# First stage, weight statistics, quantizing and output-weight loads placed anew; feed-forward turns, block ends and last norm reordered

### Which function is being tuned?

```python
x = x + layernorm(attn(layernorm(x), Wq, bq, Wk, bk, Wv, bv, Wo, bo))
x = x + layernorm(ffn(layernorm(x), w_up, w_down))

def ffn(y, w_up, w_down):
    h = bitlinear(y, w_up)            # 2048 -> 4096
    h = square(relu(h))
    return bitlinear(h, w_down)       # 4096 -> 2048

def bitlinear(x, w):
    sx = 127 / max(abs(x), axis=-1);  xq = clip(round(x * sx), -127, 127) / sx
    s = mean(abs(w));                 wq = clip(round(w / s), -1, 1) * s
    return xq @ wq.T
```

### Which lines change?

In the first stage VectorE and ScalarE copy the first two turned tiles out before they take the statistics of the third and fourth; the scaling of the biases moves behind these copies, a first logarithm is run early on ScalarE, and x tiles 1, 2, 3 each wait for one piece of the V weights (before: tiles 2 and 3 for all four), tile 4 for the K and tile 5 for the Q weights. Sixteen of the 128 statistics units move into the last three steps of this stage; the rest, and the quantizing, are spread over the heads by weights per slot instead of evenly. The sixteen loads of the output weights get slots of their own. In the output stage the turns of the first block go to tiles 3, 6, 9, 12. The last tile's attention norm and residual move behind the first products of the feed-forward. In each block the copy of the fifth turn (item 4) and one square move. The scaling of the last norm moves from VectorE to ScalarE, and the last output tile is added and stored in two halves. The diff, cut to its core:

```diff
 Q2_TR_AT = {(54, 1): 0, (56, 0): 1, (56, 1): 2, (57, 1): 3, (58, 0): 4, (60, 0): 5, (61, 1): 6, (62, 0): 7}
-Q2_DVE_AT = {(53, 0): 0, (55, 0): 1, (55, 2): 2, (56, 0): 3, (57, 1): 4, (59, 2): 5, (60, 1): 6, (61, 1): 7}
+Q2_DVE_AT = {(53, 0): 0, (55, 0): 1, (55, 2): 2, (56, 0): 3, (56, 1): 4, (59, 2): 5, (60, 1): 6, (61, 1): 7}
 Q2_ACT_AT = {(53, 0): 0, (55, 0): 1, (55, 2): 2, (57, 0): 4, (60, 1): 6, (62, 0): 7}
 Q2_BOTH = (3, 5)
-Q2_CORR_AT = {(56, 1): 0, (60, 2): 1}
+Q2_CORR_AT = {(56, 0): 0, (60, 2): 1}
...
 SQ_AT[49, 9] = [(3, 1)]
-SQ_AT[50, 9] = [(3, 0)]
+SQ_AT[51, 0] = [(3, 0)]
 SQ_AT[57, 1] = [(3, 2), (3, 3)]
 FIN_ORDER = (1, 3, 0, 2)
 FIN_AT = {83: (1,)}
 FIN_LATER_AT = {3: (3, 0), 13: (2,)}
-FIN_LAST_AT = {81: (1,), 82: (3,), 83: (0, 2)}
+FIN_LAST_AT = {81: (1,), 83: (3, 0, 2)}
...
 TOT_AT = 5 * NU + 3
 QZ_FROM = TOT_AT + 3
-Q1_AT = (6, 8, 10, 12)
-Q1_SUMS = {10: 0, 14: 1}
+Q1_AT = (3, 6, 9, 12)
+Q1_SUMS = {9: 0, 14: 1}
 VST = 130
+WO_AT = tuple(12 * NU + x for x in (8, 12, 16, 20, 24, 28, 32, 36, 41, 44, 48, 52, 56, 58, 61, 63))
 WV_AT = (0, 3, 5, 8)
 O_TR_AT = {14: 0, 15: 1, 16: 2, 17: 3}
 K_END = ((1, 2, 4, 5), (1, 3, 5, 7))
...
     return 1 if hd >= 12 else 0
 
 
-STAT_AT = [j for j in range(ST_SLOTS) if j % NU not in LAST]
-QUANT_AT = [j for j in range(QZ_FROM, 14 * NU - 4) if j % NU not in LAST]
-
-
-def spread(slots, count, j):
-
-    if j not in slots:
+EARLY = {13: 5, 14: 5, 15: 6}
+N_EARLY = sum(EARLY.values())
+
+
+def stat_weight(j):
+    hd, i = divmod(j, NU)
+    if i in LAST:
+        return 0.0
+    return 0.5 if hd in (0, 4) and i < 10 else 1.0
+
+
+def quant_weight(j):
+    hd, i = divmod(j, NU)
+    if i in LAST:
+        return 0.0
+    return 0.5 if hd == 8 and i < 10 else 0.7 if hd >= 12 else 1.0
+
+
+def spread(first, last, weight, count, j):
+
+    if not first <= j < last:
         return range(0)
-    k = slots.index(j)
-    return range(count * k // len(slots), count * (k + 1) // len(slots))
+    total = sum(weight(x) for x in range(first, last))
+    done = sum(weight(x) for x in range(first, j))
+    return range(int(count * done / total + 0.001), int(count * (done + weight(j)) / total + 0.001))
 
 
 def stat_range(j):
-    return spread(STAT_AT, NWU, j)
+    r = spread(0, ST_SLOTS, stat_weight, NWU - N_EARLY, j)
+    return range(N_EARLY + r.start, N_EARLY + r.stop) if len(r) else r
+
+
+def early_range(t):
+    a = sum(EARLY[x] for x in EARLY if x < t)
+    return range(a, a + EARLY.get(t, 0))
 
 
 def quant_range(j):
-    return spread(QUANT_AT, NWU, j)
+    return spread(QZ_FROM, 14 * NU - 4, quant_weight, NWU, j)
 
 
...
@@ -533,11 +557,11 @@
 
     def sync_prog(e):
         for i in range(NT):
-            if i == 2:
-                for k in range(4):
-                    e.wait_ge(wv_ld[k], 16)
+            if 1 <= i < 4:
+                e.wait_ge(wv_ld[i - 1], 16)
             if i == 4:
                 e.wait_ge(wk_ld[0], 16)
+            if i == 5:
                 e.wait_ge(wq_ld[0], 16)
             if i >= 4:
...
@@ -611,11 +635,17 @@
                 t = FIN_ORDER[k]
                 n = 4 * b + t
                 e.wait_ge(fin_done, 4 * b + k + 1)
-                e.dma_start(out=out[n * 128:(n + 1) * 128, :], in_=hb[t][:, D:I]).then_inc(out_st[t], 16)
+                if (b, k) == (3, 3):
+                    for s in range(2):
+                        e.wait_ge(fin_done, 4 * b + k + 1 + s)
+                        e.dma_start(out=out[n * 128:(n + 1) * 128, s * 1024:(s + 1) * 1024],
+                                    in_=hb[t][:, D + s * 1024:D + (s + 1) * 1024]).then_inc(out_st[t], 16)
+                else:
+                    e.dma_start(out=out[n * 128:(n + 1) * 128, :], in_=hb[t][:, D:I]).then_inc(out_st[t], 16)
                 if k < 2:
                     xres_load(b, k + 2)
         for t in range(4):
-            e.wait_ge(out_st[t], 16 * 4)
+            e.wait_ge(out_st[t], 16 * (5 if t == FIN_ORDER[3] else 4))
 
 
...
-                    if 12 <= (hq - 1) // 4 < 15:
-                        if hq - 1 == 4 * 14:
-                            quant_spilled()
-                        wo_load((hq - 1) // 4 - 12, (hq - 1) % 4)
                     if hd == H - 1 and qb == 1:
                         for k in range(4):
                             obn_load(k)
                     if hd == H - 1 and qb in (1, 2):
                         xr_load(qb - 1)
-                if hd == 14 and i == 16:
-                    e.wait_ge(q_mm, 4 * H)
-                    for k in range(4):
-                        wo_load(3, k)
+                if g in WO_AT:
+                    r, k = divmod(WO_AT.index(g), 4)
+                    if (r, k) == (2, 0):
+                        quant_spilled()
+                    if (r, k) == (3, 0):
+                        e.wait_ge(q_mm, 4 * H)
+                    e.wait_ge(s_mm, g + 1)
+                    wo_load(r, k)
+                if hd == 14 and i == 17:
                     e.dma_start(out=bo_b[:], in_=bo_in.partition_broadcast(128)).then_inc(bo_ld, 16)
         o_store(4 * H - 1)
...
         e.tensor_scalar(out=ident[:], in0=tri_f[:, 0:128], scalar1=0.0, scalar2=None, op0=ALU.is_equal)
-        e.wait_ge(bq_ld, 16)
-        e.tensor_scalar(out=bq_s[:], in0=bq_s[:], scalar1=sc_qk[:], scalar2=None, op0=ALU.mult)
-        e.wait_ge(bk_ld, 16)
-        e.tensor_scalar(out=bk_s[:], in0=bk_s[:], scalar1=sc_qk[:], scalar2=None, op0=ALU.mult)
         e.drain().then_inc(const_done, 1)
 
...
@@ -924,10 +951,17 @@
             square(2 * tb + 1, qh[0], tb)
 
         v_ones(0)
-        for i in range(4):
+        for i in range(2):
             ln1(i)
         for i in range(2):
             y1_out(i)
+        e.wait_ge(bq_ld, 16)
+        e.tensor_scalar(out=bq_s[:], in0=bq_s[:], scalar1=sc_qk[:], scalar2=None, op0=ALU.mult)
+        e.wait_ge(bk_ld, 16)
+        e.tensor_scalar(out=bk_s[:], in0=bk_s[:], scalar1=sc_qk[:], scalar2=None, op0=ALU.mult)
+        e.drain().then_inc(bias_done, 1)
+        for i in range(2, 4):
+            ln1(i)
         for t in range(NT):
             v_out(0, t, BANK[4 + t % 2])
             for n in turned_at(t):
@@ -939,6 +973,8 @@
                     norm_reduce(2 * norm0_at(t) + n, 4 * n + norm0_at(t), BANK[6 + n])
             if kq0_at(t) is not None:
                 qk0_out(kq0_at(t))
+            for u in early_range(t):
+                stat_unit(u)
         cap_of(0)
         e.wait_ge(ln1_applied, NT)
...
@@ -1084,8 +1120,6 @@
                 q1_prep(Q1_AT.index(i))
             if i in Q1_SUMS:
                 q1_sums(0, Q1_SUMS[i])
-        x2_finish(NT - 1)
-
         def pair_scales(b, p):
 
...
@@ -1152,12 +1186,14 @@
         def finish_tile(b, t):
             k = FIN_ORDER.index(t)
             oa = hb[t][:, D:I]
-            e.wait_ge(ln4_rs, 4 * b + k + 1)
-            e.tensor_scalar(out=oa, in0=oa, scalar1=mv4[:, 2 * t:2 * t + 1], scalar2=rs4[:, t:t + 1],
-                            op0=ALU.subtract, op1=ALU.mult)
-            e.drain()
+            e.wait_ge(ln4_applied, 4 * b + k + 1)
             e.wait_ge(xres_ld[k % 2], 16 * (2 * b + k // 2 + 1))
-            e.tensor_tensor(out=oa, in0=oa, in1=xres[k % 2][:], op=ALU.add).then_inc(fin_done, 1)
+            if (b, k) == (3, 3):
+                for s in range(2):
+                    c = slice(s * 1024, (s + 1) * 1024)
+                    e.tensor_tensor(out=oa[:, c], in0=oa[:, c], in1=xres[k % 2][:, c], op=ALU.add).then_inc(fin_done, 1)
+            else:
+                e.tensor_tensor(out=oa, in0=oa, in1=xres[k % 2][:], op=ALU.add).then_inc(fin_done, 1)
 
         for b in range(4):
             for ev, (m, k, p) in enumerate(EV):
@@ -1201,6 +1237,7 @@
                     for t in FIN_LATER_AT.get(ev, ()):
                         finish_tile(b - 1, t)
                 elif ev == 3:
+                    x2_finish(NT - 1)
                     x3_stat(NT - 1)
 
 
...
@@ -1277,10 +1314,13 @@
                          in_=otr_bank(i, half), func=ACT.Identity, bias=0.0, scale=1.0).then_inc(otr_evac, 1)
 
         e.wait_ge(const_done, 1)
-        for i in range(3):
+        e.activation(out=negC[:, 0:1], in_=eps_t[:], func=ACT.Ln, bias=e35_t[:], scale=1.0)
+        for i in range(2):
             ln1(i)
         for i in range(2):
             y1_out(i)
+        ln1(2)
+        e.wait_ge(bias_done, 1)
         for t in range(NT):
             for n in turned_at(t):
                 if n + 1 < NT:
...
                     neg_cap(hd + 1)
 
+        def ln2_apply(i):
+            row_scale(i, ln2_stats)
+            e.activation(out=at_f[i % 2][:], in_=at_f[i % 2][:], func=ACT.Identity, bias=nb_t[:, i:i + 1],
+                         scale=rs_t[:, i:i + 1]).then_inc(ln2_app, 1)
+
         def x3_row(i):
             e.wait_ge(x3_stats, i + 1)
             e.activation(out=rs3[:, i:i + 1], in_=mv3[:, 2 * i + 1:2 * i + 2], func=ACT.Ln, bias=eps_t[:], scale=1.0)
@@ -1347,9 +1392,8 @@
             if i - 2 in Q1_AT:
```

(23 more changed lines are left out.)

### What does the profiler show before the change?

One profiled execution on the slowest core, in us unless ns is written; L12 is line 12 of the kernel. 1 busy time (PEld: TensorE's weight loads), 2 busy tenths in 40 slices (PEclk: granted clock), 3 DMA queues, 4 the chain that ended last, 5 costly groups with the idle time before them and its releaser, 6 DMA issues.

```text
span 2161.9 us, 36842 instructions; the slowest of 8 cores (2133.9 to 2161.9 us)
## 1 busy us (share of the span) xinstructions
PE 2033.8 (94%) x12537; PEld 1039.8 (48%) x12537; DVE 1292.3 (60%) x2143; ACT 974.3 (45%) x1241; POOL 220.8 (10%) x380
## 2 busy tenths in 40 slices
PE   3999999899999999989899999999999999999996
PEld 1545545455555555545444444444444444444442
DVE  3747677655554555453257885576757675765644
ACT  3733333337666666765533433352244334323521
POOL 1000000000000000000101011111111111111110
PEclk9999999999999999999999999999999999999998
DMA  8659887967889787993634445435843584458344
GB/s 193 202 127 263 235 238 242 245 201 217 213 217 244 195 243 210 264 252 88 176 137 140 163 157 198 135 129 180 278 146 115 183 275 136 137 166 272 109 145 147
DMA packets 127428, 411.37 MB, mean 190 GB/s; under 512 B 12144, under 2 KB 40848, under 8 KB 120976
## 3 DMA queue, kind: packets, MB, share of 16 engines
q0 software_dynamic: 51472, 195.08, 32.4%
q1 hardware_dynamic: 75776, 213.93, 30.9%
HBM read 379.60 MB, written 62.91 MB: 205 GB/s over the span
## 4 chain that ended last, share of the span: by engine, by line
PE 78%; DMA 9%; DVE 5%; issue 3%; DVEq 2%; ACT 2%; ACTq 0%; POOL 0%; SPq 0%; POOLq 0%
PE psA L1724 19%; PE psB L1412 17%; PE psB L1724 13%; PE psB L1421 8%; DMA wbuf<-wffl 6%; PE psA L1638 6%; PE psB L1504 4%; PE psA L1485 4%; PE psB L1638 3%; PE psT L1621 1%; DMA wv<-wvl 1%; DVE wst_c L855 1%; DMA xt<-x 1%; DMA o_sp<-ot 1%; PE psT L1585 1%
## 5 line engine op out<-in xcount | busy, mean ns | idle before, releaser
L1255 ACT ACTIVATE pt<-psA,negC 128x1024 bf16<-128x1024 f32 (+1 forms) x320 | 313.8, 985 | 295.4 <-PE psA L1485 195.0
L1724 PE MATMUL psA<-wst_u,q1a 128*128 128x512 fp8e4 x1152 | 261.8, 379 | 5.3 <-ACT sn L1379 3.3
L1421 PE MATMUL psB<-wv,y_fm 128*128 128x512 bf16 x1024 | 244.5, 385 | 18.1 <-ACT y_fm L1230 15.2
L1412 PE MATMUL psB<-y_fm,wq 128*128 128x512 bf16 x1024 | 241.2, 383 | 2.6 <-DVE dg L834 2.6
L1412 PE MATMUL psB<-y_fm,wk 128*128 128x512 bf16 x1024 | 239.9, 382 | 3.1 <-DVE nrm L817 2.2
L1504 PE MATMUL psB<-vg,pt 128*128 128x129 bf16 x2176 | 178.0, 221 | 34.2 <-DVE ot L914 23.7
L1504 PEld LDWEIGHTS psB<-vg,pt 128*128 128x128 bf16 x2176 | 148.5, 98 | 113.5 <-issue 46.3
L692 POOL DMA_DIRECT2D wst_u<-t_sp x224 | 131.7, 590 | 684.5 <-PE psA L1724 663.9
L1724 PEld LDWEIGHTS psA<-wst_u,q1a 128*128 128x128 f16 x1152 | 112.1, 98 | 142.1 <-issue 8.4
L1485 PE MATMUL psA<-qh,kh 128*128 128x512 bf16 (+3 forms) x640 | 178.6, 350 | 0.0
L855 DVE TENSOR_REDUCE wst_c<-wbuf 128x1 f32<-128x1024 f32 x128 | 150.4, 1211 | 27.3 <-DMA wbuf<-wffl 27.0
(11 more groups left out here) (162 smaller groups left out, 2659.1 us busy)
## 6 DMA issues: line engine op xcount, KB each, us to landing
wbuf<-wffl SPq DMA_DIRECT2D x256, 512.0 KB, 6.3
wst_u<-t_sp POOLq DMA_DIRECT2D x224, 512.0 KB, 4.5
xt<-x SPq DMA_DIRECT2D x16, 1024.0 KB, 7.4
t_sp<-tb SPq DMA_DIRECT2D x32, 512.0 KB, 7.2
xr<-x POOLq DMA_DIRECT2D x16, 1024.0 KB, 6.9
out<-hb SPq DMA_DIRECT2D x16, 1024.0 KB, 6.3
t_sp<-cb SPq DMA_DIRECT2D x32, 384.0 KB, 6.2
wv<-wvl POOLq DMA_DIRECT2D x16, 512.0 KB, 10.3
```

The lines of the kernel that those rows point to most:

```text
L1255: e.activation(out=p_t[g % 3][:, 0:w], in_=S2[g % 2][:, 0:w], func=ACT.Exp, bias=negC[:, hd:hd + 1], scale=1.0).then_inc(exp_done, 1)
L1412: mm = e.matmul(bank, w[:, c * 128:(c + 1) * 128], y1_fm[:, c * S + r * 512:c * S + (r + 1) * 512], start=(c == 0), stop=(c == DC - 1))
L1421: mm = e.matmul(bank, y1_fm[:, c * S + t * 128:c * S + (t + 1) * 128], wv[:, c * 512:(c + 1) * 512], start=(c == 0), stop=(c == DC - 1))
L1724: mm = e.matmul(bank, lhs[:, (8 * s + c) * 128:(8 * s + c + 1) * 128], wst[:, (i % NSL) * SLW + c * 512:(i % NSL) * SLW + (c + 1) * 512], ...
```

### How fast was the old version?

| | |
|---|---|
| time, median of 3 runs (range) | 2159.16 us (2158.46 to 2166.88) |
| the profiled execution's own time | 2163.49 us |
| its span (slowest core, 7) | 2161.9 us |
| spans of the eight cores | 2133.9 to 2161.9 us |
| TensorE matmul busy | 2033.8 us (94%) |
| VectorE busy | 1292.3 us (60%) |
| ScalarE busy | 974.3 us (45%) |
| mean granted TensorE clock, core 7 | 0.988 |
| DMA | 411.37 MB, 190 GB/s in the mean |

### What was predicted before the run?

TensorE, busy for 94% of the span, was taken as the bound, so only what fills its gaps counts. Terms -6 -8 -3.7 -6 -2 -5 +15, about -16 us, gave 2143 us, range 2127 to 2160.

### What happened to the run time?

Change in run time: +1.5%.

The changed kernel takes 2194.44 us (median of 4 runs, 2192.02 to 2196.01). The ratio to the kernel before is 1.0151, 95% interval 1.0122 to 1.0181: slower by 1.5%, where 2143 us was forecast.

A forecast was written before the change was run, and what follows sets the result against it.

The forecast's parts named there:

- the scaling on ScalarE: End of the kernel: scaling moved off VectorE for the last four tiles, with the last store in halves, 5 us less.
- The early units: End of the first stage: sixteen statistics units hold VectorE 19.5 us before the first cap, five loaded ahead; costs 15 us.
- The slower way that the prediction itself named: First stage: eleven remaining early loads hold the first cap over 30 us, giving 2171 us; slower by over 0.5%: 0.11.
- The start: Before the first V product: copies that V needs go ahead of later tiles' statistics; 6 of 15.2 us credited.
- The heads: Waits for the attention output, 23.7 us, partly in heads 0, 4, 8: half weight work in first slots gains 8 us.
- The last attention norm: Before the first snapshot, at the feed-forward's opening: the norm leaves the snapshot's way, gaining 3.7 us.
- The moved turn: Feed-forward blocks: the earlier copy of the fifth turn removes most of 4 x 2.1 us, gaining 6 us.
- The output stage: Output stage: spreading the four first-block turns gains 2 us.
- The end: After the last products, until 2157.6: four tiles' scaling moved to ScalarE and the last store in halves gain 5 us.

### Why was the prediction wrong?

The forecast was 2143 us, faster by 0.7%; the time is 2194.4 us, a ratio of 1.0151 to the kernel before. The main cause is two pieces of work moved in front of what TensorE waits for. Sixteen statistics units (sums of weights) in the first stage hold back head 0 (ratio 1.0088 with them alone taken out). The scaling of the last norm on ScalarE holds back the first snapshots of blocks 1 to 3, ScalarE's copies of the products that open a block (1.0079 with that alone taken back). With both taken back the kernel is level with the one before: 1.0013 (1.0000 to 1.0025). The forecast failed twice over: it left out the loss of the scaling, some 20 us, and it counted about 30 us of gains, wait by wait, that came to nothing together.

- **The step that failed: the scaling on ScalarE was counted only at the end of the kernel.** The prediction said that VectorE's scaling of the last four tiles ends the span, that ScalarE can take it, and that this gives 5 us. It did not look at the other three block ends, where ScalarE must copy the next block's first two products to free their banks. There two scalings of 2.1 us and their small steps come first; TensorE waits 4.0 to 4.2 us each time (12.3 us together) and then runs for a while at 0.50 of its clock: at the three openings the next 32 matmuls take 8.6, 9.4 and 9.3 us, start to start, where the 32 before the first wait took 6.9, which is another 6.6 us. With the scaling back on VectorE in blocks 0 to 2, the stretch from block 0's first snapshot to the last product is 823.1 us instead of 844.1. That term, about +20 us in the median over the eight cores, was missing.
- **The early units were seen and sized low.** The forecast said: sixteen units of 1.2 us hold the cap (the bound that the first exponential waits for), five are loaded, +15 us. In the changed kernel the cap comes at 167.7 us, 33 us after the last squares at 134.5; 19.4 us are the units (16 x 1.21) and 11.8 us their waits for loads. Taking the units out opens head 0 25.2 us earlier, of which 18.9 us are left after the heads. In the kernel before, the units alone cost about 17 us. With only the five that were already loaded, and the scaling taken back too, nothing was lost (0.9994). The slower way that the prediction itself named, the cap held over 30 us while input loads still bound the start, for 2171 us, came true as to the cap (33 us); the start gained a little all the same.
- **The start gave what was forecast, or a little less.** The forecast credited 6 of the 15.2 us because input loads would still come late. The first V product came 7.9 us earlier, and 3.8 us of that were left at the first exponential without the early units. VectorE waited 13.00 us for the second tile, whose load now waits for a piece of the V weights, and 6.30 us for the fifth. In the timeline of the changed kernel:

```profile
23.71 2.47 DVE L812 BATCH_NORM_STATS2 stats<-xt 128x6 f32<-128x512 f32 x4 [13.00 <-DMA xt<-x]
...
44.77 2.47 DVE L812 BATCH_NORM_STATS2 stats<-xt 128x6 f32<-128x512 f32 x4 [6.30 <-DMA xt<-x]
```

- **The heads did not gain.** Forecast -8 us from half the weight work in the first slots of heads 0, 4 and 8. Without the early units, the stretch from the first exponential to the first output product took 906.4 us, 6 us more than the 900.2 of before. With both pieces of work taken back the waits for the attention output fell there from 22.8 to 18.9 us, but the waits for VectorE's V copies rose from 0.6 to 6.6 us; that the weight work moved into the later slots delays these copies is likely and not shown. The size is loose: the changed kernel, and the one with the scaling alone taken back, run the same program in this stretch and took 900.1 and 897.0 us.
- **The last attention norm gave at most 2.5 us of the 3.7.** Block 0 got shorter by that in the kernel with the scaling alone taken back (207.1 against 209.6 us). But its opening still waits 3.3 us: the norm's scaling is gone from ScalarE's order there, and the small row statistics of the tile before stand in front of the snapshot and wait for VectorE:

```profile
1333.25 0.29 ACT L1355 ACTIVATE rs<-mv,eps_t 128x1 f32<-128x1 f32 x1 [13.66 <-DVE mv L1033]
...
1334.83 1.89 PE L1778 MATMUL psB<-wst_u,q1a 128*128 128x512 fp8e4 x8 [3.32 <-ACT sn L1423]
```

- **The moved turn gave nothing.** Forecast -6 us from four waits of 2.1 us for a turn's copy. They became waits of 0.8 us, and two waits of 1.0 us for the staged rows (rows that ScalarE prepares for the turn) appeared in each block, while a wait of 0.8 us for a snapshot went: 2.8 us a block instead of 2.9. With the scaling taken back, blocks 1 and 2 take 208.1 us, the same as before.
- **The output stage got 2 us longer instead of 2 shorter:** 256.1 us against 254.2, with the waits for turned attention rows up from 2.8 to 6.0 us. The spread turns were not tried alone. From the first output product to block 1's first snapshot, which takes in block 0's gain, it is 463.6 us with the scaling alone taken back against 464.9.
- **The end gave 1.7 us of the 5.** After the last product 17.9 us pass instead of 19.6. The last tile's addition now waits 3.93 us for its residual rows, whose load is sent only when an earlier tile has freed the buffer:

```profile
2182.42 0.38 SPq L621 DMA_DIRECT2D xres<-x_sp  x1
...
2188.46 2.36 DVE L1194 TENSOR_TENSOR hb<-hb,xres 128x1024 f32<-128x1024 f32 x2 [3.93 <-DMA xres<-x_sp]
```

On the median core the measured terms are -4 (start), +19 (early units), +6 (heads), +2 (output stage), -2.5 (block 0's opening), 0 (turns), -1.7 (end) and +20 (scaling), together about +39; its span grew by 38.4 us. Against the forecast's sum of -16 that is some 55 us: about 30 are gains that did not come, 20 the scaling and 4 the early units. Of the forecast's gains only the start, the end and the last attention norm kept their sign and part of their size; in the heads, the turns and the output stage other waits grew as these shrank, and one loss was not in the sum at all. Not tried one by one: the spreading of the units over the heads, the slots of the output weights, the spread turns and the input loads; what each gives alone is open.

### What carries over to other kernels?

Before work is put into an engine's idle time, look at what stands behind it in that engine's order and who waits for that: idle time in front of a short link of the critical chain is worth only the part that the work and its loads surely fit. When a piece of work moves to another engine, price every place where it runs, not only the one it was moved for. A wait that is removed is a gain only if the stage gets shorter by it: here several came back as waits on other work.

### What did the runs show of the hardware?

These pauses of TensorE cost more than their length. In the 18.0 us wait before the first head the granted clock fell, and from 145 to 162 us, through the rest of the wait and the short burst behind it, it was 0.50. Even the waits of 4 us at the block openings were followed by half clock: at block 1 it read 1.00 while TensorE waited (1543.1 to 1547.1 us) and 0.50 from 1548.5 to 1551.0, when TensorE was at work again. That is 0.76 in the mean of 7 us, a loss of about 1.7 us (7 x 0.24) beside the wait itself.
